# Moving the down projection of a tile behind the second gate/up chunk of the next tile

### What does this kernel compute?

```python
def fp4_quant_dequant(x):            # blocks of 16 along the last axis
    xb = x.reshape(shape[:-1] + (shape[-1] // 16, 16))
    scale = jnp.max(jnp.abs(xb), axis=-1, keepdims=True) / 6.0
    xn = xb / jnp.maximum(scale, 1e-12)
    q = _GRID[jnp.searchsorted(_MID, jnp.abs(xn))] * jnp.sign(xn) * scale
    ...
def fp4_linear(x, w):
    return jnp.einsum('bsk,nk->bsn', fp4_quant_dequant(x), fp4_quant_dequant(w))

gate = fp4_linear(xn, w_gate)        # 1024 -> 2816
y = fp4_linear(xn, w_up)
h = jax.nn.silu(gate) * y
x = x + attn1 + fp4_linear(h, w_down)   # 2816 -> 1024
```

### Which lines change?

The three steps at the end of a tile (down projection `td`, addition `vf`, store `yo`) are no longer emitted at once. They are kept as a closure and emitted in the next tile behind its second chunk (`fi == 1`), and after the loop for the last tile. Two waits are added: the loads of a tile wait for the last gate/up chunk of the tile before, and the first copy into `hqT_scr` waits for the down projection that read it.

```diff
     def ph_l1d():
+        pend_td = [None]
         for t in range(NT):
             def yl(y, t=t):
+                if t >= 1:
+                    b.wait(y, "t", tok.get("_gu1", 0))
                 if t >= 2:
                     b.wait(y, "t", tok[f"gud{t - 2}"])
                     b.wait(y, f"so{t % 2}", tok.get(f"st{t - 2}", 0))
...
                 b.step(tensor=tg, scalar=sg_)
                 b.step(vector=vh_)
+                if fi == 1 and pend_td[0] is not None:
+                    pend_td[0]()
+                    pend_td[0] = None
...
                 def vhq(v, t=t, bb=bb, blks=blks, pb=pb):
                     b.wait(v, "t", tok["_htr"])
+                    if bb == 0 and t >= 1:
+                        b.wait(v, "t", tok[f"gud{t - 1}"])
...
-            b.step(tensor=td)
-            b.step(vector=vf)
-            b.step(sync=yo)
+
+            def tail(td=td, vf=vf, yo=yo):
+                b.step(tensor=td)
+                b.step(vector=vf)
+                b.step(sync=yo)
+            pend_td[0] = tail
+
+        if pend_td[0] is not None:
+            pend_td[0]()
+            pend_td[0] = None
```

### Where does the old version spend its time?

The page is one execution under the profiler, slowest core; times in us unless marked ns, Lnnn a source line. Parts: engine busy times, 40 slices in busy tenths (PEclk is TensorE's granted clock), DMA queues, the critical chain, the costliest instruction groups (busy, mean ns, idle before and its releaser), DMA issues. The chain is left out here.

```text
span 8234.9 us, 47713 instructions; the slowest of 8 cores (8129.2 to 8234.9 us)
## 1 busy us (share of the span) xinstructions
PE 4157.7 (50%) x14086; PEld 1593.8 (19%) x14086; DVE 4300.6 (52%) x6932; ACT 1023.3 (12%) x1500; POOL 125.0 (2%) x326
## 2 busy tenths in 40 slices
PE   3298888898864114567888860000000333334333
PEld 1133333333321112211111110000000111111111
DVE  3332333333325773332211139999999766766666
ACT  0110111011100001223343420000000000110000
POOL 0000000000000000000000000000000000000000
PEclk8577889788986556655555555555555666666666
DMA  3112112211111000000000000000000000000000
GB/s 67 41 16 31 20 28 31 31 17 30 31 21 32 29 27 0 0 0 0 0 0 0 0 8 23 23 23 23 24 22 23 11 13 13 7 13 13 13 13 9
DMA packets 147020, 150.11 MB, mean 18 GB/s; under 512 B 77639, under 2 KB 116555, under 8 KB 146764
## 3 DMA queue, kind: packets, MB, share of 16 engines
q0 software_dynamic: 51104, 61.87, 4.9%
q1 hardware_dynamic: 95660, 85.18, 3.5%
HBM read 187.77 MB, written 20.97 MB: 25 GB/s over the span
## 5 line engine op out<-in xcount | busy, mean ns | idle before, releaser
L1566 DVE RECIPROCAL row_scr<-bank 1x512 f32<-1x512 f32 x64 | 214.1, 3345 | 915.3 <-PE bank L1516 875.9
L1798 PE MATMUL bank<-wgqT,xq_tileD 128*128 128x512 bf16 (+1 forms) x768 | 363.2, 473 | 550.7 <-DVE hf_scr L1814 408.6
L685 DVE TENSOR_TENSOR racc_tok<-racc_tok,bank 128x512 bf16<-128x512 bf16 x240 | 165.1, 688 | 837.4 <-PE bank L668 824.0
L784 PE MATMUL bank<-xnT_hi,wslot 128*128 128x512 bf16 x2048 | 528.8, 424 | 69.6 <-DVE cwb_e L754 44.6
L1807 ACT ACT_TABLE_LOAD x96 | 123.2, 1283 | 3160.1 <-PE bank L1800 2403.1
L805 PE MATMUL bank<-xnT_hi,wslot 128*128 128x512 bf16 x2048 | 496.7, 405 | 10.8 <-PEq L48 3.7
L1733 PE MATMUL bank<-ident_f,qb_c 128*128 128x128 f32 x264 | 64.3, 424 | 694.6 <-DVE qb_c L1028 672.5
L1733 PE MATMUL bank<-ident_f,qbG 128*128 128x128 f32 x264 | 64.2, 424 | 692.2 <-DVE qbG L1028 692.2
L1514 PE MATMUL bank<-Ppool,Vbuf 128*64 128x512 bf16 x640 | 404.6, 632 | 14.7 <-ACT Ppool L1492 5.9
L1516 PE MATMUL bank<-Ppool,ones_colb 128*1 128x512 bf16 x640 | 372.1, 581 | 0.0
L1800 PE MATMUL bank<-wuqT,xq_tileD 128*128 128x512 bf16 (+1 forms) x768 | 359.7, 468 | 0.0
(11 more groups left out here) (278 smaller groups left out, 6973.2 us busy)
## 6 DMA issues: line engine op xcount, KB each, us to landing
wslot<-L_ffn_Wg POOLq DMA_DIRECT2D x16, 1024.0 KB, 11.2
wslot<-L_ffn_Wu POOLq DMA_DIRECT2D x16, 1024.0 KB, 15.5
wd_buf<-L_ffn_Wd POOLq DMA_DIRECT2D x16, 1024.0 KB, 19.5
wstr<-L_ffn_w_gate SPq DMA_DIRECT2D x22, 512.0 KB, 3.6
wstr<-L_ffn_w_up SPq DMA_DIRECT2D x22, 512.0 KB, 3.5
x_res<-x SPq DMA_DIRECT2D x4, 2048.0 KB, 27.1
xspill<-x_res SPq DMA_DIRECT2D x16, 512.0 KB, 3.3
wstr<-L_ffn_w_down SPq DMA_DIRECT2D x16, 512.0 KB, 3.4
```

The costliest lines, as they stand in the source:

```text
L685: ii = v.tensor_tensor(d2, d2, pk, op.add)
L784: ii = tt.matmul(banks[m], wgv[:, c, m * 128:(m + 1) * 128], xnT_hi[:, c, psl], start=(c == 0), stop=(c == NC - 1))
L1566: ii = v.reciprocal(row_scr[0:1, 0:512], dnb)
L1798: tt.matmul(pg[:, 0:fw], xq_tile[t % 2][:, cc, :], wgqT[:, cc, f0:f0 + fw], start=(cc == 0), stop=(cc == NC - 1))
```

### How long did it take before?

| what | value |
|---|---|
| time, median of 3 runs | 8173.46 us (8159.35 to 8310.04) |
| profiled execution, its own time | 8236.53 us |
| its span on the slowest core | 8234.9 us |
| VectorE (DVE) busy over the span | 4300.6 us, 52% |
| TensorE (PE) busy over the span | 4157.7 us, 50% |
| ScalarE (ACT) busy over the span | 1023.3 us, 12% |

### What was predicted before the run?

VectorE was taken to set the last stage's pace; its waits of 158.5 and 204.2 us, less 84 to 116 us given back, save 247 to 279 us. Taking 260 us off 8173 us gives 7913 us, between 7870 and 7965 us.

### Did it help?

Faster: a run takes 3.0% less time than it did.

| what | before | after |
|---|---|---|
| time, median of 10 runs | 8187.89 us | 7925.49 us |
| lowest of these runs | 8159.35 us | 7904.24 us |
| ratio | | 0.9701 (95% interval 0.967 to 0.9732) |
| profiled execution: its own time, span of its slowest core | 8236.53, 8234.9 us | 7969.99, 7968.3 us |
| last stage, first to last product of a gate and an up chunk, median of 8 cores | 1766.9 us | 1518.6 us |

The last row is taken from the trace of every core: the first and last start of the multiplication that makes `hf_scr`. It leaves out what happens in earlier stages and the end of the last tile. In some executions the cores of one die show a lower granted clock and a longer time; the medians contain these executions and the ratio leaves them out. The ratio is a gain of about 244 us on 8173 us.

The account below looks back on a forecast made before the run.

Parts of the forecast that it names:

- The down projection leaves VectorE's path: Last stage: down projection, moved behind the next tile's second gate/up chunk, stops holding VectorE; 158.5 us for 15 tiles.
- The loads leave it too: Tile boundaries: loads put ahead of the store land early, taking VectorE's second wait, 204.2 us in 15 boundaries, off the path.
- The saving is 247 to 279 us, some 260 us: Last stage: 362.7 us of VectorE's waits, less 84 to 116 us given back; 260 us taken off 8173 us.
- What is left at a boundary is 5.6 to 7.75 us, by the clock that the first chunk is granted: Tile boundary: first gate/up chunk and its activation remain, 7.75 us at a clock of 0.61, about 5.6 us at full clock.
- the 0.61 that it put beside 7.75 us: Tile boundary: clock read for the 7.75 us from the first gate matmul to VectorE's start.
- TensorE's 135.4 us of waiting for loads lie within VectorE's second wait: Tile boundaries: TensorE's waiting for loads makes 135.4 us within VectorE's 204.2 us of waits in 15 boundaries.
- The two waits are added up, and the whole first chunk is given back: Last stage: 158.5 us and 204.2 us make 362.7 us; 15 boundaries of 5.6 to 7.75 us are given back.
- The strongest way to miss, loads that come late, about 8025 us: Tile boundaries: loads held by a store or the new wait; only the down projection leaves the path, some 150 us.

### Why was the prediction right?

The main cause of the gain: between two tiles VectorE, which sets the pace of the last stage, no longer stands still for the down projection nor for the loads that stood behind the store in SyncE's queue. In the mean of all boundaries and cores its idle time there fell from 24.0 to 7.4 us, and the stage from 1766.9 to 1518.6 us, while VectorE's own busy time over the whole kernel stayed at 4300 us. VectorE's waits at a boundary in four kernels (mean of 15 boundaries and eight cores, from the traces) and the length of the stage:

| kernel | wait for the down projection | wait for the next tile's first chunk | both | stage |
|---|---|---|---|---|
| before | 10.5 us | 13.5 us | 24.0 us | 1766.9 us |
| down projection moved, loads issued only at the boundary | 0 | 13.2 us | 13.2 us | 1606.0 us |
| loads issued earlier, down projection left in place | 11.9 us | 2.9 us | 14.8 us | 1627.8 us |
| the change: both | 0 | 7.4 us | 7.4 us | 1518.6 us |

- **The down projection leaves VectorE's path.** Right. With the down projection moved and the loads issued only at the boundary, the stage lost 160.9 us. The slack it moved into is real: with the down projection of every tile computed twice (19.16 us instead of 9.66 at a boundary) the stage took 1516.9 us, no more than with one pass.
- **The loads leave it too.** Right. With the loads alone issued earlier, and the down projection left in place, the stage lost 139.1 us. In the changed kernel they go out 40 us before their tile.
- **The saving is 247 to 279 us, some 260 us.** Right, at the lower edge: the stage lost 248.3 us, and the ratio of the runs, 0.9701, is about 244 us (219 to 270 by its interval). Both waits went as forecast; what had to be given back for the first chunk was 7.4 us a boundary, where a saving of 260 us had left room for only 6.85 us.
- **What is left at a boundary is 5.6 to 7.75 us, by the clock that the first chunk is granted.** Right in the mean, 7.4 us, but single boundaries took 5.94 to 9.21 us. In the changed kernel's trace the granted clock over the first 3.8 us of the chunk was 1.00 where the wait was 5.94 us and 0.60 where it was 8.84 us. Where the loads were issued only at the boundary, the clock was 0.50 through the transposes and 0.53 in the 5 us behind the 6.38 us for which TensorE waited, and matmuls started 0.42 to 0.43 us apart instead of 0.21 to 0.22: the levels of 1.2 and 2.4 GHz. The Trainium skill (TensorE: Matmul & The Clock Gate, section "Wait — 56ns, not 53.3ns?") gives 426.7 and 215.7 ns from start to start for 512 columns; the traces agree. One reading behind the forecast was off without harm to the sum: the 0.61 that it put beside 7.75 us is the mean of 13 us that include TensorE's wait, and over the chunk and its activation (7448 to 7456 us) the clock was 0.72.
- **TensorE's 135.4 us of waiting for loads lie within VectorE's second wait.** Only in part: at the boundary shown TensorE began to wait at 7439.7 us, and VectorE was busy with the additions until 7442.9 us, so about 3.1 of the 8.84 us cost VectorE nothing. The sum did not use this figure.
- **The two waits are added up, and the whole first chunk is given back.** Right for the change as a whole; the gains of its two parts do not add up to it. Done alone, the two parts save 160.9 + 139.1 = 300 us, 51.7 us more than together. The table has the reasons. With only the loads earlier, the next chunk runs under VectorE's two pairs of additions and costs 2.9 us; once the additions have moved into the next tile, that cover is gone and the chunk costs 7.4 us, 67 us more over 15 boundaries. On the other side, with only the loads earlier the wait for the down projection grew by 1.4 us a boundary, 21 us, which the full change does not pay; the rest, 5 us, is the chunk's wait of 13.2 instead of 13.5 us with the down projection moved alone. The forecast came out because it gave back the whole first chunk at every boundary, with no additions to cover it.
- **The strongest way to miss, loads that come late, about 8025 us.** It did not occur, but its price was right: made to happen by issuing the loads at the boundary, it gave a ratio of 0.9838 (0.9783 to 0.9892), which is about 8034 us on the 8166.11 us measured beside it.

### What carries over to other kernels?

When one engine sets the pace, look at what it does between two rounds of the loop, and move everything it need not wait for into its own busy time: here 9.66 us of matmuls a tile became free, and twice as many were free too. Check the order in each queue as well: a load emitted behind a store also waits for what the store waits for. In the kernel before it was issued 0.5 us behind the store; issued 40 us ahead of its tile, nothing waited for it. When two waits follow one another, value them together: the second may have been partly hidden behind work that the first change moves away.

### What did the runs show that was not expected?

The clock at the start of the work behind the transposes differs from one boundary to another. At the boundary shown of the changed kernel TensorE had stood still for 33 us and then did nothing but transposes; the clock rose from 0.50 to 1.00 while the last of them ran:

```profile
7269.03 1.94 PE L1842 MATMUL bank<-ident_f,hq_strip 128*128 128x128 f32 x8 [33.00 <-DVE hq_strip L1104]
...
7273.00:7274.00 1.00, 0.79 (x4) 0.45 (x3) 0.91 (x6) 0.00 (x0) 0.00 (x0) 0.50 0.00 0
7274.00:7275.00 1.00, 1.00 (x6) 0.52 (x4) 0.59 (x4) 0.00 (x0) 0.00 (x0) 0.66 0.00 0
7275.00:7276.00 1.00, 0.02 (x1) 0.00 (x0) 0.91 (x6) 0.00 (x0) 0.00 (x0) 1.00 0.00 0
```

With only the loads earlier, it was 0.50 through the transposes and 0.75 in the first 5 us of the down projection, which took 10.94 us instead of 9.66. VectorE's wait for the down projection was 9.96 us, that of the full clock, in 96 of 128 cases in the kernel before and in 7 of 128 with only the loads earlier. In windows of that kernel's trace:

```profile
7271.00:7279.00 8.00, 5.76 (x23) 4.15 (x24) 5.24 (x23) 0.00 (x0) 0.00 (x0) 0.50 0.00 1
7279.00:7284.00 5.00, 5.00 (x18) 1.96 (x17) 0.00 (x0) 0.00 (x0) 0.00 (x0) 0.75 0.00 0
```

The Trainium skill (TensorE: Matmul & The Clock Gate, section "Part 4: PE-mode transpose") says, from one kernel's measurement, that the full clock does not engage for TensorE's transpose mode. The traces do not tell whether these f32 transposes ran in that mode. If they did, the boundary of the changed kernel differs from the page, since the clock was full before the first matmul behind them; the boundary with only the loads earlier would fit it. Why the same sequence comes out in two ways stays open here.

Of the 5.94 us left at the boundary shown, 1.28 us is a load of ScalarE's table. The group of the page after shows one such load for each of the 96 chunks, though the function is always the same:

```profile
L1810 ACT ACT_TABLE_LOAD x96 | 123.2, 1283 | 2899.4 <-PE bank L1803 2109.1
```

The Trainium skill (ScalarE: Activation LUTs, section "What ACT_TABLE_LOAD costs") gives the same 1283 ns for it and, with a drain of about 1380 ns on top, speaks of it as the price of a switch to a different set. No such drain shows between load and activation here: the load ends at 7281.45 us and the activation starts at 7281.47 us. Whether these loads can be left out was not tried.
